# Graph attention with hyperbolic maps: folded attention weight, another form of ELU, five chunks instead of six, small preparation steps on GpSimd

## The edit

- The attention weight is folded into the first weight: `wga = wg @ wa`. H comes from `zT @ wga`; the product with `wg` alone stays, for the row norms, whose squares ScalarE now takes from PSUM for all eight groups. The weight product in the tail becomes a transposition.
- ELU + 1 is computed as max(min(e, 1), z + 1), where e = exp(z). In the tails with `lean` ScalarE makes z + 1 beside e, and VectorE makes one pass over each half; the squares get a bias of -1 and the later exponential a bias of -f. ScalarE sums all of the tail's squares there.
- The chunks are 8, 8, 8, 4, 4, with new places for the tails.
- Eight small operations of the preparation (the Newton step of rstd and what follows from it) are on GpSimd.
- The maximum and minimum over all nodes are broadcast by TensorE and reduced on VectorE, the minimum only beside the second mask tile. The weights come in one transfer.

```diff
-CHUNK = [8, 8, 8, 4, 2, 2]
+CHUNK = [8, 8, 8, 4, 4]
...
+for place, stages in {
+    (3, 2): [(2, 0)],
+    (3, 4): [(2, 1)], (3, 5): [(2, 2)], (3, 6): [(2, 3)], (3, 7): [(2, 4)],
+    (4, 1): [(2, 5), (3, 0)], (4, 2): [(2, 6)], (4, 3): [(2, 7), (2, 8), (3, 1)], (4, 4): [(3, 2)],
+    (4, 5): [(3, 3), (3, 4)], (4, 7): [(3, 5), (3, 6), (3, 7), (3, 8)] + [(4, stage) for stage in STAGES],
...
# tail_vector, ELU
+                if not lean:
+                    own("rden1")
+                    for turn, h in enumerate((1, 0)):
...
+                            ins = eng.tensor_scalar(out=yo[:, b, :], in0=Z_block(n, b), scalar1=s["rden"][:, b:b + 1],
+                                                    scalar2=1.0, op0=ALU.mult, op1=ALU.add)
...
-                    step(eng.tensor_scalar(out=Eo[:, B, :], in0=Eo[:, B, :], scalar1=1.0, scalar2=-1.0,
-                                           op0=ALU.min, op1=ALU.add))
-                    own(f"em{h}")
-                    for b in blocks:
-                        ins = eng.scalar_tensor_tensor(out=yo[:, b, :], in0=Z_block(n, b), scalar=s["rden"][:, b:b + 1],
-                                                       in1=Eo[:, b, :], op0=ALU.mult, op1=ALU.max)
+                    step(eng.scalar_tensor_tensor(out=yo[:, B, :], in0=Eo[:, B, :], scalar=1.0, in1=yo[:, B, :],
+                                                  op0=ALU.min, op1=ALU.max))
# tail_scalar
                         ins = eng.activation(Eo[:, b, :], Z_block(n, b), ACT.Exp, scale=s["rden"][:, b:b + 1])
+                        if lean:
+                            ins = eng.activation(yo[:, b, :], Z_block(n, b), ACT.Identity,
+                                                 scale=s["rden"][:, b:b + 1], bias=1.0)
# tail_tensor
-                    last = nc.tensor.matmul(Z_block(n, b), accS[:, (o + b) * P:(o + b + 1) * P], wa[:, :],
-                                            start=(b == blocks[0]), stop=(b == blocks[-1]))
+                    last = nc.tensor.transpose(Z_block(n, b), accS[:, (o + b) * P:(o + b + 1) * P], ident[:, :])
# GpSimd, preparation
+            eng.wait_ge(prep_act, PA["rstd0"])
+            eng.tensor_tensor(d, r0, r0, op=ALU.mult).then_inc(rstd_done, 1)
...
+            eng.tensor_tensor(pair[:, 0, :], d, u1, op=ALU.mult).then_inc(u1_done, 1)
# VectorE, preparation: these steps are gone
-            mul(c["d"][:, :], c["r0"][:, :], c["r0"][:, :])
...
-            for u in range(ACT_SQUARES, QN - 2):
-                square_H(u)
...
-            eng.tensor_reduce(out=gmm[:, :], in_=misc[0:1, 0:2 * P].rearrange("o (a p) -> o a p", a=2),
-                              axis=AX.X, op=ALU.max).then_inc(gmm_done, 1)
...
+            eng.wait_ge(max_all, 1)
+            step(eng.tensor_reduce(out=shift[:, :], in_=misc[:, 0:P], axis=AX.X, op=ALU.max, negate=True), shift_ready)
# ScalarE, preparation
             def copy_H(u):
...
+                eng.wait_ge(hp_done, u + 1)
+                eng.activation(H[:, B, :], tp_ring[u % 4].rearrange("p (b d) -> p b d", d=D),
+                               ACT.Copy).then_inc(H_done, 1)
+
+            def square_H(u):
+
                 eng.wait_ge(zw_done, u + 1)
...
+                for b in range(QB):
+                    rows = zw_ring[u % 3][:, b * P + 1:(b + 1) * P]
+                    ins = eng.activation(rows, rows, ACT.Square, accum_out=c["wq"][:, u * QB + b:u * QB + b + 1])
                 ins.then_inc(sqH_done, 1)
...
             for u in range(U):
                 if u + 3 < U:
                     copy_zT(u + 3)
-                copy_H(u)
+                square_H(u)
...
+            for u in range(U - 2):
+                copy_H(u)
             eng.wait_ge(roots_ready, 1)
# TensorE
+            for u in range(U):
+                folded_product(u)
...
-                    if k == (1 if c_i < 3 else 0):
+                    if k == 1:
                         tail_tensor(eng, CHUNK[before], OFFSET[before], main[before])
```

More of the change, by code:

```diff
@@ L37 @@
 TILES = sum(COUNT)
-OFFSET = [0, 0, 0, 8, 0, 2]
+OFFSET = [0, 0, 0, 8, 0]
 ROOM = 12
@@ L47 @@
 QN = NB // QB
-ACT_SQUARES = 4
 XG = 4
@@ L71, with build @@
 NV, NA = len(V), len(A)
-STAGES = range(10)
+STAGES = range(9)
 PHASES = range(9)
[L76 to L95, removed]
+WIDE_TAIL = {(0, 4): 0, (0, 7): 1, (0, 9): 2, (0, 10): 3, (0, 11): 4, (0, 15): 5, (1, 0): 6, (1, 1): 7, (1, 2): 8}
+AFTER_TILE = {(c + 1 + later, k): [(c, stage)] for c in range(2) for (later, k), stage in WIDE_TAIL.items()}
+for place, stages in {
[3 more added lines that the diff above has]
+    (4, 5): [(3, 3), (3, 4)], (4, 7): [(3, 5), (3, 6), (3, 7), (3, 8)] + [(4, stage) for stage in STAGES],
+}.items():
+    AFTER_TILE[place] = AFTER_TILE.get(place, []) + stages
+SCALAR_ORDER = [(c, phase) for c in range(2) for phase in PHASES]
+SCALAR_ORDER += [(2, phase) for phase in range(7)] + [(3, 0), (2, 7), (3, 1), (2, 8)]
+SCALAR_ORDER += [(3, phase) for phase in range(2, 9)] + [(4, phase) for phase in PHASES]
+def build(nc, x, adj_t, weights, out):
     f32, bf16, f16, i32 = mybir.dt.float32, mybir.dt.bfloat16, mybir.dt.float16, mybir.dt.int32
@@ L120, in by_block @@
             return ring[:, slot, :].rearrange("p (j i) -> p j i", j=PER[c])
-        arena = masks[:, MASKS - 2:MASKS, :].rearrange("p s n -> p (s n)").bitcast(f32)
+        arena = masks[:, MASKS - 3:MASKS, :].rearrange("p s n -> p (s n)").bitcast(f32)
         used = [0]
@@ L130, in build @@
         z = sb("z", [P, NB, D], f32)
-        junk = masks[:, 0:MASKS - 2, :].rearrange("p s n -> p (s n)").bitcast(f32).rearrange("p (b d) -> p b d", d=D)
+        junk = masks[:, 0:MASKS - 4, :].rearrange("p s n -> p (s n)").bitcast(f32).rearrange("p (b d) -> p b d", d=D)
         zT = split[:, :, :, :].rearrange("p a b d -> p (a b d)").bitcast(f32).rearrange("p (b d) -> p b d", d=D)
@@ L140, in build @@
         ident = sb("ident", [P, P], f32)
-        wg = prep(P)
+        w_in = prep(2 * P + 1)
+        wa, wg, a2s = w_in[:, 0:P], w_in[:, P:2 * P], w_in[:, 2 * P:2 * P + 1]
         wgT = prep(P)
-        wa = sb("wa", [P, P], f32)
         waT = prep(P)
-        a2s = prep(1)
+        wga = prep(P)
         v_sb = prep(1)
@@ L148, in build @@
         hmean = sb("hmean", [P, 1], f32)
+        minus_one = sb("minus_one", [P, 1], f32)
+        lift_row = prep(P)[0:1, :]
         stats = prep(NB * 6).rearrange("p (b n) -> p b n", n=6)
@@ L230, in build @@
         sqH_done = sem("sqH_done")
+        hp_done = sem("hp_done")
         z_done = sem("z_done")
         tmm_done = sem("tmm_done")
-        tmmT_done = sem("tmmT_done")
-        gmm_done = sem("gmm_done")
-        gmm_all = sem("gmm_all")
+        max_all = sem("max_all")
+        min_all = sem("min_all")
         wide_done = sem("wide_done")
@@ L239, in build @@
         hsum_done = sem("hsum_done")
+        rstd_done = sem("rstd_done")
+        u1_done = sem("u1_done")
+        span_done = sem("span_done")
+        z1_done = sem("z1_done")
         hmean_done = sem("hmean_done")
@@ L308, in _ @@
                         unit(c * 2 + h, lambda k, q: wide_quarters[c * WT + k, h, q])
[L309 to L328, removed]
+                for c in (3, 4):
+                    u = 2 * WIDE_N + c - 3
+                    with eng.Fori(0, COUNT[c]) as k:
+                        for side in range(2):
+                            eng.wait_ge(g_free, k * 2 + (u * WT + side + 1))
+                            for q in range(2):
+                                eng.dma_start(rawG[:, :, q * 256:(q + 1) * 256],
+                                              slim_quarters[k + TILE0[c], side, q]).then_inc(g_raw, 16)
+                    eng.wait_ge(g_dve, u * NV + NV)
+                    eng.dma_start(out_blocks[:, u * SLIM_B:u * SLIM_B + SLIM_B, :],
+                                  xs[:, u * SLIM_B:u * SLIM_B + SLIM_B, :]).then_inc(stored, 16)
                 eng.wait_ge(stored, 16 * (CHUNKS + UNITS))
@@ L378, in tail_vector @@
             if 1 in stages:
+                if not lean:
+                    own("rden1")
+                    for turn, h in enumerate((1, 0)):
+                        if turn:
+                            eng.wait_ge(ta, ab + A["e0"])
+                        for b in halves_of[h]:
+                            ins = eng.tensor_scalar(out=yo[:, b, :], in0=Z_block(n, b), scalar1=s["rden"][:, b:b + 1],
+                                                    scalar2=1.0, op0=ALU.mult, op1=ALU.add)
+                        ins.then_inc(z1_done, 1)
+                    eng.wait_ge(z1_done, 2)
                 for h, blocks in enumerate(halves_of):
@@ L421, in tail_vector @@
                                               in1=s["ryn"], op0=ALU.mult, op1=ALU.mult))
+                own("f")
+                step(eng.tensor_scalar(out=s["nf"], in0=s["f"], scalar1=-1.0, scalar2=None, op0=ALU.mult))
             if 5 in stages:
-                eng.wait_ge(ta, ab + A["sig"])
```

(112 more changed lines are left out.)

104 lines of the change are left out of this document (30 added, 74 removed).

## The program it belongs to

```python
h = maximum(layernorm(x), 0)
logx = logmap0(h)                          # arccosh(first) * rest / norm(rest), first := 0
tmp = concat([0, logx[:, 1:] @ W_gcn])
h_in = logmap0(proj(expmap0(tmp)))
h = h_in @ W_att
e = h @ a_att[:128] + (h @ a_att[128:]).T
att = softmax(where(adj > 0, e, -9e15), axis=1)
emb = proj(elu(att @ h))
out = x + expmap0(sigmoid(logmap0(emb)))
```

## Where the time went without the edit

| what | value |
|---|---|
| time, median of 3 runs | 208.53 us (208.47 to 208.99) |
| profiled execution: its time, its span | 207.75 us, 206.0 us |
| TensorE (PE) busy | 149.5 us (73%) |
| VectorE (DVE) busy | 144.5 us (70%) |
| ScalarE (ACT) busy | 84.4 us (41%) |
| GpSimd (POOL) busy | 48.2 us (23%) |
| chain that ended last, by engine | PE 52%, DVE 29%, ACT 6%, DMA 6% |

### Profiler output for the unedited kernel

How to read it: one execution, slowest core, us unless ns; L and a number is a source line. 1 busy time by engine, 2 the same in 40 slices (tenths; PEclk the granted TensorE clock), 3 DMA queues, 4 the chain that set the end, 5 groups by cost and what they waited for, 6 DMA issues and landing times.

```text
span 206.0 us, 2829 instructions
## 1 busy us (share of the span) xinstructions
PE 149.5 (73%) x799; PEld 88.7 (43%) x810; DVE 144.5 (70%) x662; ACT 84.4 (41%) x314; POOL 48.2 (23%) x75
## 2 busy tenths in 40 slices
PE   0668900149999999999999999999995939546200
PEld 0568800025655556544446444436431726435100
DVE  0888999689997530893991975845948596688543
ACT  2235782169200003749104657005594605442340
POOL 2991000018886230142375240000000000000000
PEclk9999965558999999999999999999997596999955
DMA  3999999999999999999999999999999970001800
GB/s 118 292 221 213 213 213 216 213 213 213 216 212 215 212 215 212 215 212 213 215 215 211 213 216 214 212 212 214 215 213 211 216 154 5 0 0 44 340 0 29
DMA packets 11089, 38.07 MB, mean 185 GB/s; under 512 B 1472, under 2 KB 1856, under 8 KB 11072
## 3 DMA queue, kind: packets, MB, share of 16 engines
q0 software_dynamic: 9216, 33.56, 81.4%
q1 hardware_dynamic: 1856, 4.33, 6.0%
HBM read 69.34 MB, written 2.10 MB: 347 GB/s over the span
## 4 chain that ended last, share of the span: by engine, by line
PE 52%; DVE 29%; ACT 6%; DMA 6%; issue 3%; SPq 2%; DVEq 0%; ACTq 0%
PE acc L989 44%; DVE masks L748 7%; DMA xs<-in_x_dram 6%; PE Z L530 4%; DVE masks L614 3%; PE spare L976 3%; DVE y L387 2%; DVE xs L369 2%; DVE z L647 2%; ACT y L505 2%; SPq L269 1%; DVE masks L582 1%; ACT accS L479 1%; DVE E L359 1%; DVE E L383 1%
## 5 line engine op out<-in xcount | busy, mean ns | idle before, releaser
L989 PE MATMUL acc<-masks,split 128*128 128x512 bf16 (+1 forms) x565 | 119.9, 366 | 16.4 <-DVE masks L748 15.8
L989 PEld LDWEIGHTS acc<-masks,split 128*128 128x128 f16 x576 | 57.4, 103 | 70.3 <-DVE masks L748 19.2
L748 DVE TENSOR_SCALAR masks<-raw,w_bf 128x1024 bf16<-128x1024 bf16 (+2 forms) x192 | 63.5, 390 | 9.3 <-PE acc L989 6.2
L544 POOL DMA_DIRECT2D raw<-in_adj_t_dram x64 | 47.0, 758 | 73.9 <-DVE masks L748 66.6
L377 DVE RECIPROCAL s_rden<-Z 128x4 f32<-128x4 f32 (+2 forms) x12 | 2.0, 173 | 20.6 <-PE Z L530 20.5
L472 ACT ACTIVATE E<-y 128x127 f32<-128x127 f32 x46 | 13.6, 297 | 4.8 <-DVE y L387 4.7
L479 ACT ACTIVATE accS<-acc,hmean 128x512 f32<-128x512 f32 (+2 forms) x12 | 5.9, 541 | 22.0 <-PE acc L989 21.9
L484 ACT ACTIVATE E<-Z,s_rden 128x128 f32<-128x128 f32 x32 | 9.0, 378 | 6.4 <-DVE s_rden L377 6.4
L359 DVE SCALAR_TENSOR_TENSOR E<-y 128x127 f32<-128x127 f32 x18 | 4.4, 287 | 10.4 <-ACT y L510 10.3
L589 DVE BATCH_NORM_STATS2 masks<-xs 128x6 f32<-128x128 f32 x32 | 6.6, 280 | 6.7 <-DMA xs<-in_x_dram 6.7
L901 ACT ACTIVATE hmean<-spare 128x1 f32<-128x1 f32 x1 | 0.2, 171 | 26.8 <-PE spare L976 26.8
(11 more groups left out here) (129 smaller groups left out, 134.8 us busy)
## 6 DMA issues: line engine op xcount, KB each, us to landing
raw<-in_adj_t_dram POOLq DMA_DIRECT2D x64, 512.0 KB, 35.4
xs<-in_x_dram SPq DMA_DIRECT2D x4, 512.0 KB, 7.3
out_dram<-xs SPq DMA_DIRECT2D x3, 512.0 KB, 3.6
out_dram<-xs SPq DMA_DIRECT2D x1, 256.0 KB, 4.4
out_dram<-xs SPq DMA_DIRECT2D x2, 128.0 KB, 2.0
wa<-in_w_att_dram SPq DMA_DIRECT2D x1, 64.0 KB, 3.1
masks<-in_w_gcn_dram SPq DMA_DIRECT2D x1, 63.0 KB
masks<-in_a_dram SPq DMA_DIRECT2D x1, 0.5 KB, 3.4
```

The costliest lines, as they stand in the source:

```text
L544: eng.dma_start(raw[:, tile % SLOTS, :], adj_t[tile]).then_inc(raw_in[tile % SLOTS], 16)
L748: ins = eng.tensor_scalar(out=by_block(masks, tile % MASKS, c_i)[:, j, :], in0=by_block(raw, tile % SLOTS, c_i)[:, j, :], scalar1=0.0, sca ...
L989: ins = nc.tensor.matmul(sums[c_i][:, I], part[:, b, :], m[:, I], start=(part is hi and b == 0), stop=(part is lo and b == NB - 1))
```

## Expected

Preparation, adjacency stream and end bound the kernel in turn: last product at 171 to 172 us plus 18 to 19 us gives a span about 190 us; about 2.5 us and friction make 194 us, 8 in 10 between 188.5 and 201.

## Timing with the edit

The kernel now needs 5.3% less time.

The changed kernel takes 197.61 us (median of 4, 197.43 to 198.08) against 208.72 us before (208.47 to 208.99): ratio 0.9471, 95% interval 0.9449 to 0.9493, so 11.1 us less. The profiled execution took 198.08 us over a span of 196.3 us.

What follows compares the result with a forecast made beforehand.

Steps and rivals of the forecast that it cites:

- VectorE kept the small chunks waiting: Between 163 and 191 us, behind the full DMA stream: VectorE busy 22.15 of 28 us while TensorE waits.
- VectorE's work from 139 us to the last mask: Small chunks: estimated to fall from 37.5 to about 25 us, so VectorE no longer ends behind the DMA.
- 64 masks of 256 elements: VectorE's masks in the small chunks: 13.2 us, to become thirty-two of 512 at 347 ns each, 11.1 us.
- the products end with the transfers: End of the adjacency stream: last tile near 169 to 170 us, last product at 171 to 172 us.
- the last tail: End behind the last product, four blocks instead of two: 18 to 19 us, against about 15 us with two.
- some friction between the last two tails: At the kernel's end: an addition without its own size, counted on the way from about 190 us span to 194 us.
- distance from span to time: Whole kernel: measured time expected about 2.5 us above the span of about 190 us.
- the start: Preparation: sixteen more squares cost ScalarE 7.8 us and make it the limit; first product within about a microsecond of before.
- the new ELU as relief: Small chunks' tails: sixteen products with Z (4.9 us) and their minus-one pass leave VectorE, mostly for ScalarE.

## Looking back

### Why the prediction was right in side and range, and 3.6 us too fast

**The main cause.** The kernel became 11.1 us faster (197.61 against 208.72 us) mostly because the last two chunks of two blocks were merged into one of four. That alone, put into the kernel before, took it from 209.01 to 202.06 us; put back alone in the changed kernel, it cost 5.5 us (203.14 us). It pays in two ways. VectorE makes 32 fewer mask operations: with the last chunk's masks cut into as many operations as before the kernel took 200.0 us, 2.4 us more (3.3 us by the ratios to the kernel before, 1.9 us by the spans of the two profiled runs). What is left of the 5.5 us is by subtraction the removed tail: 3.1 us by the medians, 1.6 us by the ratios. No run shows it alone, but the traces agree: the tails of the small chunks run one behind the other, and from the reading of chunk 3's sums to the end the kernel before takes 46.6 us with three of them, the changed one 37.0 us with two.

**Right: VectorE kept the small chunks waiting.** The prediction read from the windows that VectorE and not DMA ended the products between 163 and 191 us, and estimated VectorE's work from 139 us to the last mask to fall from 37.5 to 25 us. The windows give 36.8 us before (139 to 189.2 us) and 24.1 us after (139 to 174 us). One term of it was mis-read: 13.2 us for 64 masks of 256 elements is a busy time, in which records overlap, and 11.1 us for 32 of 512 is count times duration. By busy time 56 masks of 512 took 15.8 us in the changed kernel, so 32 take 9.0 us, and the masks give back 4.2 us and not 2.1.

**Wrong: less work was taken to mean that the products end with the transfers.** The prediction put the last product at 171 to 172 us, some 2 us behind the last tile. The stream ended near 167 us (the DMA row's drop), yet the last product ended at 176.5 us (172.86 + 3.63). VectorE was not full; its and ScalarE's lists are in a fixed order. VectorE's last two mask tiles began at 171.66 us, some 4.5 us after the stream, because the small operations of chunk 3's tail stood ahead of them in its list (the last at 171.58 us). That tail had begun late: ScalarE read the sums of chunk 3 at 159.32 us, 6.1 us after their last product, because the tail of chunk 2 stood ahead of them in ScalarE's list, and that tail had itself begun late, behind mask tiles and the end of chunk 1's tail. The Trainium skill, "TensorE: Matmul & The Clock Gate", section "Architectural detail: the array is 16× 32×32, not 1× 128×128", says that ScalarE and VectorE take their queues strictly in order; the trace agrees, with those 6.1 us. A sum of busy time says when an engine could be done; with lists in order one has to follow the row of tails, which was not done. This is the 4.5 to 5.5 us by which the last product was placed too early. And the last product no longer set the end: ScalarE was in chunk 3's tail until it read the last sums, and the chain that ended last holds no product with masks from 155 us on.

**Nearly right: the last tail.** The prediction estimated 18 to 19 us for a last tail of four blocks and some friction between the last two tails. From the reading of the last sums (177.56 us) to the end of the span it took 18.7 us; the friction, ScalarE being still in the tail before, was 1.1 us (176.5 to 177.56). The time lay 1.8 us above the span in the profiled execution, not 2.5. So the last product, 4.5 to 5.5 us later than forecast, is the one term that was far off; the smaller friction and the smaller distance from span to time gave a little of it back.

**Half right, without effect: the start.** The prediction expected ScalarE as the new limit of the preparation, with 7.8 us more for squares, and the first product within about a microsecond of before. ScalarE did become the limit: its squares cost 7.0 us more and ended at 26.3 us, and VectorE then waited 3.4 us for a ScalarE operation behind them. Yet the first product came 4.1 us earlier (40.70 against 44.77 us), because VectorE's part shrank by more: its squares (3.3 us) and the Newton steps left it, and the way to the maximum became shorter. Two of its steps show where: the reciprocal behind the Newton steps began 1.4 us earlier (30.38 against 31.81 us), the product that broadcasts the maximum 2.9 us earlier (37.18 against 40.12 us). Little of it counts in the changed kernel: with 4.1 us of idle work put into the preparation the first product came at 45.11 us and the kernel took 198.32 us, 0.7 us more. ScalarE pauses 4.54 us behind the reading of chunk 2's sums in the changed kernel and 1.15 us in that run, so a start some 4 us later mostly fills this pause.

**Wrong without effect: the new ELU as relief.** The prediction counted the products with Z, and the minus-one pass, as time that leaves the path. With the old ELU back in the first four tails the kernel took 198.31 us, the same within its interval. The new form takes 5.5 us from VectorE and puts 11.4 us on ScalarE, and the row of tails passes through both.

**Open.** The merge explains 5.5 to 7.0 of 11.1 us. Start and ELU, each put back alone, change 0.7 us, and the places of a tail's second half nothing clear of noise. How the remaining 4 to 5.5 us divide among transpositions in place of weight products, the new form of the last tail, the early start together with them, and other combinations was not separated. One part can be seen: TensorE is full from the first product to the sums of chunk 2, which takes 93.9 us before and 91.9 us in the changed kernel with its start put back, and the eight transpositions of a tail take 1.04 us where its weight products took 2.05 us, twice in that stretch. It is an estimate: the granted clock in that stretch was 0.98 before and 0.99 in that run, the changed kernel itself, at 0.97, takes 93.7 us there, and no run put the weight products back alone. In the profiled runs the merge alone is 4.3 us of span behind the whole change: 2.0 us at chunk 3's sums (161.30 against 159.32 us) and 2.4 us from there to the last sums (20.7 against 18.2 us); the last link is equal (18.6 and 18.7 us).

### What to carry to other kernels

When the end of a kernel is a row of small stages that follow one another, look for the point from which the row starts and compare it in both traces before adding up busy times: here 6 us won ahead of it were lost at that point, and all of the gain came behind it. Small last chunks shorten the last stage but add a link and more, smaller operations on the engine that feeds them; merging two links can be worth more than the longer last one costs. A start moved earlier can be lost to a transfer or to the order of a list between it and the end, and a delay put in by design shows in one run whether it is: here 4.4 us of delay cost 0.7 us.

### What the runs showed of the hardware

- On ScalarE a per-partition column as bias has a price, for which the prediction had no term: the exponential over 128x128 elements took 389 ns with a column as scale and 482 ns with columns as scale and bias, 93 ns more. The square with a sum took 296 ns with a constant bias and 443 ns with a column, but these records overlap; in the changed kernel's tail of chunk 2 one square followed another every 0.29 us with the constant and every 0.39 us with the column. The Trainium skill, "ScalarE: Activation LUTs", section "What ACT_TABLE_LOAD costs", says that each such column adds about 93 ns; the exponentials agree, and so does the pace of the squares.
- The eight small operations of 128x32 on GpSimd took 253 to 403 ns each, where VectorE's of before took 182 to 208 ns. No wait for them shows in the trace: they ended at 27.45 us, and the ScalarE operation that needs the last of them began at 29.74 us.
